# Four key result buffers and a re-ordered projection stage in an attention and feed-forward layer

**Profile.** One profiled execution on the slowest core, in us unless ns is written; L12 is line 12 of the kernel. 1 busy time (PEld: TensorE's weight loads), 2 busy tenths in 40 slices (PEclk: granted clock), 3 DMA queues, 4 the chain that ended last, 5 costly groups with the idle time before them and its releaser, 6 DMA issues.

```text
span 2177.3 us, 43761 instructions; the slowest of 8 cores (2164.6 to 2177.3 us)
## 1 busy us (share of the span) xinstructions
PE 1979.4 (91%) x14220; PEld 1008.0 (46%) x14220; DVE 1281.7 (59%) x2291; ACT 1592.5 (73%) x1796; POOL 167.4 (8%) x265
## 2 busy tenths in 40 slices
PE   4699999999986999999999899899999887899998
PEld 2244444444433455555545555455554333444443
DVE  4456565656544656756666576566563524677675
ACT  2154554554627999999999899898999997555551
POOL 2000110110100000000000000000000000111110
PEclk9899999999998999999999999999999999999999
DMA  9577796895744152442522514424327502544441
GB/s 223 130 242 236 231 295 193 251 285 186 235 145 151 64 180 69 127 136 84 171 69 88 179 60 137 151 79 130 123 74 184 180 1 72 170 148 162 156 145 58
DMA packets 122630, 326.76 MB, mean 150 GB/s; under 512 B 10928, under 2 KB 47920, under 8 KB 118832
## 3 DMA queue, kind: packets, MB, share of 16 engines
q1 hardware_dynamic: 84352, 202.32, 30.0%
q0 software_dynamic: 38064, 121.65, 18.8%
HBM read 235.84 MB, written 96.47 MB: 153 GB/s over the span
## 4 chain that ended last, share of the span: by engine, by line
PE 55%; DVE 14%; ACT 13%; issue 9%; DMA 8%; DVEq 1%; ACTq 0%; POOL 0%; SPq 0%; POOLq 0%
ACT Pb L994 9%; PE pb L617 9%; PE psS L721 8%; PE psS L582 7%; PE pb L747 6%; PE pb L750 6%; PE pb L766 6%; DMA wfb<-WpT 3%; DMA wfb<-WfT 2%; DMA K_dram<-kr 2%; PE pb L775 2%; PE pb L839 2%; ACT hT L1004 1%; PE psS L566 1%; PE pb L751 1%
## 5 line engine op out<-in xcount | busy, mean ns | idle before, releaser
L994 ACT ACTIVATE Pb<-psS,bias 128x1024 bf16<-128x1024 f32 x1088 | 1112.4, 1141 | 58.0 <-PE psS L723 43.4
L721 PE MATMUL psS<-Q_sb,Ksb 64*128 64x512 bf16 (+3 forms) x1280 | 411.9, 346 | 58.4 <-ACT Pb L994 43.4
L723 PE MATMUL psS<-Q_sb,Ksb 64*128 64x512 bf16 (+3 forms) x1280 | 419.4, 352 | 0.0
L747 PE MATMUL pb<-Pb,Vsb 64*128 64x512 bf16 (+3 forms) x1280 | 333.9, 346 | 11.5 <-DVE ey L1228 10.7
L748 PE MATMUL pb<-Pb,Vsb 64*128 64x512 bf16 (+3 forms) x1280 | 335.5, 349 | 0.0
L750 PE MATMUL pb<-Pb,Vsb 64*128 64x512 bf16 (+3 forms) x1280 | 331.5, 346 | 3.7 <-DVE Pb L1284 2.4
L751 PE MATMUL pb<-Pb,Vsb 64*128 64x512 bf16 (+3 forms) x1280 | 333.7, 349 | 0.0
L766 PE MATMUL pb<-xn,wfc 64*128 64x512 bf16 x1024 | 305.1, 381 | 31.2 <-DVE zst L1258 31.2
L775 PE MATMUL pb<-xn,wfc 64*128 64x512 bf16 x1024 | 305.5, 382 | 0.0
L1284 DVE TENSOR_TENSOR Pb<-Pb,masks 128x512 bf16<-128x512 bf16 (+1 forms) x320 | 117.2, 367 | 233.2 <-ACT Pb L994 232.5
L721 PEld LDWEIGHTS psS<-Q_sb,Ksb 64*128 64x128 bf16 x1280 | 110.5, 93 | 307.5 <-issue 280.7
(11 more groups left out here) (127 smaller groups left out, 2667.6 us busy)
## 6 DMA issues: line engine op xcount, KB each, us to landing
xt<-x_kv SPq DMA_DIRECT2D x64, 512.0 KB, 9.2
z_dram<-zst SPq DMA_DIRECT2D x128, 256.0 KB, 3.4
zb<-z_dram POOLq DMA_DIRECT2D x64, 512.0 KB, 5.1
V_dram<-Vst SPq DMA_DIRECT2D x16, 1536.0 KB, 15.3
Vsb<-V_dram SPq DMA_DIRECT2D x32, 768.0 KB, 7.8
tab<-tabk SPq DMA_DIRECT2D x16, 1024.0 KB, 8.0
K_dram<-kr SPq DMA_DIRECT2D x64, 256.0 KB, 5.8
gt<-WfT POOLq DMA_DIRECT2D x32, 512.0 KB, 8.1
```

Source lines behind the costliest of these rows:

```text
L721: e.matmul(b[:, o:o + w], Ksb[0:64, 128 * kc:128 * (kc + 1)], Q_sb[0:64, qc + 128 * a:qc + 512], start=True, stop=True)
L723: mm = e.matmul(b[:, 512 + o:512 + o + w], Ksb[64:128, 128 * kc:128 * (kc + 1)], Q_sb[64:128, qc + 128 * a:qc + 512], start=True, stop=Tru ...
L747: e.matmul(oA, wA[0:64], pA[0:64], start=first, stop=last)
L994: e.activation(out=Pb[G % 5][:], in_=psS[G % 2][:], func=AF.Exp, scale=0.125, bias=bias8[:, q:q + 1]).then_inc(s_ex, 1)
```

**Timings so far.**

| what | value |
|---|---|
| median of 3 runs | 2186.19 us (2183.66 to 2289.87) |
| profiled execution, its own time | 2178.87 us |
| its span | 2177.3 us (cores 2164.6 to 2177.3) |
| busy: TensorE, ScalarE, VectorE | 1979.4, 1592.5, 1281.7 us (91%, 73%, 59%) |
| TensorE busy in 0 to 140 us | 92.5 us |
| TensorE busy in 140 to 200, 200 to 260, 260 to 320 us | 59.58, 56.50, 59.52 us |
| DMA share in 15 to 30, 30 to 45, 45 to 60, 60 to 80, 80 to 100 us | 1.16, 1.09, 1.05, 0.98, 0.22 |
| first key projection of the second group starts | 60.42 us |
| values of the first group: start, end | 85.32, 104.7 us |
| values of the last group: start, end | 631.17, 649.6 us |
| TensorE waits after unit 0 for VectorE's copy `ey` (L1228) | 10.7 us, to 675.7 us |

**Task.**

```python
xn = layernorm(x)                                  # no weights
Q = xn @ Wq + bq;  K = xn @ Wk + bk;  V = xn @ Wv + bv
Q, K = rope(Q, K)                                  # even/odd pairs over the whole width
ctx = causal softmax attention, 16 heads of 64     # scores / sqrt(64)
s = ctx @ Wo + bo
h = layernorm(gelu(xn @ ternary(W_fc).T)) * ln_w + ln_b
g = silu(h @ ternary(W_proj).T)
y = x + s * g
```

**Patch.**

`kr` gets two more tiles, so a rotation waits for the store of four projections before and not of two. In the first group norms come one projection later. The values of the first group are made between the keys of the second. In the middle groups each transpose and its copy come one projection later, next to other neighbours. In the last group the odd value projections use kA and kB, and the norms come later. VectorE's `proj_over` moves from step 10 to step 26.

```diff
+    kr += [sbA(f"kr{i}", [128, 1024], BF16) for i in (2, 3)]
-    q_ko = [S("q_ko0"), S("q_ko1")]
+    q_ko = [S(f"q_ko{i}") for i in range(4)]
...
+    def v_banks(g, sub):
+        return (kA, kB) if g == NG - 1 and sub % 2 else (v0[:], v1[:])
...
         def store_k(g, p):
-                        in_=kr[n % 2][:].rearrange("p (r c) -> p r c", r=2)).then_inc(q_ko[n % 2], 16)
+                        in_=kr[n % 4][:].rearrange("p (r c) -> p r c", r=2)).then_inc(q_ko[n % 4], 16)
...
         def project_v(g, sub):
-            if v:
+            if g == NG - 1:
+                e.wait_ge(s_vev, 2 * (v - 1) if sub else 2 * v)
+            elif v:
                 e.wait_ge(s_vev, 2 * v)
...
-                for half, bank in ((0, v0), (1, v1)):
+                for half, bank in enumerate(v_banks(g, sub)):
...
-        for p in range(4):
-            project_k(0, p)
-            if p == 1:
-                e.wait_ge(q_c0, 16 * 3)
-            if p:
-                norms(KU(0, p - 1), p - 1, ku)
+        project_k(0, 0)
+        project_k(0, 1)
+        project_k(0, 2)
+        e.wait_ge(q_c0, 16 * 3)
+        norms(KU(0, 0), 0, ku)
+        project_k(0, 3)
+        norms(KU(0, 1), 1, ku)
         for sub in range(4):
             transpose_x(1, sub)
+        norms(KU(0, 2), 2, ku)
         norms(KU(0, 3), 3, ku)
         for p in range(4):
             project_k(1, p)
...
                 norms(KU(1, p - 1), p - 1, ku)
-        for sub in range(4):
-            project_v(0, sub)
+            project_v(0, p)
         for sub in range(4):
             transpose_x(2, sub)
             project_v(1, sub)
...
             project_k(g, 1)
+            project_v(g, 1)
             transpose_x(g + 1, 0)
-            project_v(g, 1)
             e.wait_ge(s_uk, 2 * g)
             norms(KU(g, 0), 0, ku)
+            project_k(g, 2)
             transpose_x(g + 1, 1)
-            project_k(g, 2)
             norms(KU(g, 1), 1, ku)
+            project_v(g, 2)
             transpose_x(g + 1, 2)
-            project_v(g, 2)
+            project_k(g, 3)
             transpose_x(g + 1, 3)
-            project_k(g, 3)
             norms(KU(g, 2), 2, ku)
             project_v(g, 3)
...
         g = NG - 1
-        for p in range(4):
-            project_k(g, p)
-            if p == 1:
-                e.wait_ge(s_uk, 2 * g)
-            norms(*((KU(g, p - 1), p - 1, ku) if p else (KU(g - 1, 3), 3, ku)))
+        project_k(g, 0)
+        norms(KU(g - 1, 3), 3, ku)
+        project_k(g, 1)
+        project_k(g, 2)
+        e.wait_ge(s_uk, 2 * g)
+        norms(KU(g, 0), 0, ku)
+        project_k(g, 3)
+        norms(KU(g, 1), 1, ku)
         project_q(3, 0)
+        norms(KU(g, 2), 2, ku)
+        project_q(3, 1)
         norms(KU(g, 3), 3, ku)
-        project_q(3, 1)
         project_q(3, 2)
...
+            if G == 1:
+                e.wait_ge(s_vev, 8 * NG)
...
         def rotate_k(g, p):
             n = 4 * g + p
-            if n >= 2:
-                e.wait_ge(q_ko[n % 2], 16 * (n // 2))
-            rotate(KU(g, p), p, g + g // 4, kr[n % 2][:].rearrange("p (k t) -> p k t", k=2))
+            if n >= 4:
+                e.wait_ge(q_ko[n % 4], 16 * (n // 4))
+            rotate(KU(g, p), p, g + g // 4, kr[n % 4][:].rearrange("p (k t) -> p k t", k=2))
...
         for G in range(NSTEP):
             u, q, s, parts = STEPS[G]
-            if G == G0[1]:
+            if G == 26:
                 proj_over(e)
```

More of the change, by code:

```diff
@@ L347, in proj_over @@
         e.wait_ge(s_gd, 3)
-        e.wait_ge(q_ko[0], 16 * 32)
-        e.wait_ge(q_ko[1], 16 * 32)
+        for i in range(4):
+            e.wait_ge(q_ko[i], 16 * NG)
         e.wait_ge(q_vo[0], 16 * 8)
@@ L443, in sync_program @@
                 store_v(NG - 1)
+            for i in range(4):
+                e.wait_ge(q_ko[i], 16 * 4 * (r + 1))
             for i in range(2):
-                e.wait_ge(q_ko[i], 16 * 8 * (r + 1))
                 e.wait_ge(q_vo[i], 16 * 2 * (r + 1))
@@ L615, in project_v @@
             for fc in range(8):
-                for half, bank in ((0, v0), (1, v1)):
-                    mm = e.matmul(bank[:], xnT[g % 2][:, fc * 512 + sub * 128:fc * 512 + (sub + 1) * 128],
+                for half, bank in enumerate(v_banks(g, sub)):
+                    mm = e.matmul(bank, xnT[g % 2][:, fc * 512 + sub * 128:fc * 512 + (sub + 1) * 128],
                                   Wv_sb[:, fc * D + 512 * half:fc * D + 512 * (half + 1)],
@@ L916, in copy_v @@
                 e.wait_ge(q_vo[g % 2], 16 * (g // 2))
-            for half, bank in ((0, v0), (1, v1)):
+            for half, bank in enumerate(v_banks(g, sub)):
                 dst = Vst[g % 2][:].rearrange("p (q c k d) -> p q c k d", q=8, c=4, k=3)
                 e.copy(out=dst[:, 4 * half:4 * half + 4, sub, 0:3:2, :],
-                       in_=bank[:].rearrange("p (q k d) -> p q k d", q=4, k=2)).then_inc(s_vev, 1)
+                       in_=bank.rearrange("p (q k d) -> p q k d", q=4, k=2)).then_inc(s_vev, 1)
         def gabs(j):
@@ L940, in scalar_program @@
         rstd(2)
+        copy_v(0, 0)
         for p in range(1, 4):
             copy_qk(KU(1, p), p, (kA, kB), bkc)
-        for sub in range(4):
-            copy_v(0, sub)
+            copy_v(0, p)
         for sub in range(4):
@@ L954, in scalar_program @@
             copy_qk(KU(g, 1), 1, (kA, kB), bkc)
+            copy_v(g, 1)
             copy_x(g + 1, 0)
-            copy_v(g, 1)
-            copy_x(g + 1, 1)
             gabs(js[1])
             copy_qk(KU(g, 2), 2, (kA, kB), bkc)
+            copy_x(g + 1, 1)
+            copy_v(g, 2)
             copy_x(g + 1, 2)
-            copy_v(g, 2)
-            copy_x(g + 1, 3)
             gabs(js[2])
             copy_qk(KU(g, 3), 3, (kA, kB), bkc)
+            copy_x(g + 1, 3)
             copy_v(g, 3)
```

**After the run.** Faster: a run takes 1.5% less time than it did.

The kernel after the change takes 2152.32 us (median) where the kernel before took 2185.05 us; the ratio is 0.9851, 95% interval 0.9829 to 0.9874, so it is 1.5% faster. The profiled execution's span fell from 2177.3 to 2150.0 us. In some runs of most kernels here one die was disturbed; ratios, and times called undisturbed, leave those out.

The account below looks back on a forecast made before the run. The prediction took TensorE to bound the projections once loads are in, with DMA engines full at the start to about 80 us. Savings of 15 + 8 + 2 = 25 us off about 2184 gave 2159 us, range 2147 to 2172.

Parts of the forecast that it names:

- 15 at the start: Start: four buffers end rotation waits, alternating banks hide copies; projections and norms end near 90 us, not 105; 15 us off.
- 8 in the middle: Middle groups: transposes waited 11.1 us for normalised rows; one projection (3.45 us) later they should find them; 8 us off.
- 2 in the last group: Last group: four banks remove nearly all of 2.5 us of copy waits, one norm costs 0.4; 2 us off.
- TensorE busy 99% of the middle: Middle: once loads are in, TensorE sets the time of the projections, being busy 99% there.
- the keys of the second group at 54 us: Start: with four buffers rotations no longer wait, so these keys start at about 54 us and not 60.4.
- the first values near 62: Start: the first value projection needs Wv, issued at about 5 us and 56.5 us on the way; starts near 62.
- The four buffers: Start: two key result buffers made VectorE wait 25.7 us for stores; with four, rotations no longer wait.
- 7.4 us for copies of values: Start: TensorE lost 7.4 us in values waiting for their own two banks to be copied; alternating banks hide the copies.
- The later hand-over of VectorE: After unit 0: brings nothing; TensorE's 10.7 us wait hangs on a weight tile loaded after GpSimd's unchanged hand-over.
- The strongest objection: Later transposes delay x loads, TensorE waits 2 us or more in 13 groups, start stays bound by DMA queues: 2195 us.

**Why the prediction was right, and which terms were off.**

The prediction gave 25 us off, made of 15 at the start, 8 in the middle and 2 in the last group, and 2159 us. The kernel took 2152.32 us, 33 us off; the traces show 12.8, 16.4 and 2.5 us as medians over the cores, and 9.4, 16.1 and 2.5 us from the slowest core of one to that of the other. So the start was put 2 to 6 us too high and the middle 8 too low. Where the sum of 25 us came near, 27.3 us between the spans of the two slowest cores, it was by luck, since these two errors ran against each other.

**Main cause.** About half of the gain is the middle groups: each transpose of the next group's rows comes one projection later, so it no longer waits for VectorE to normalise the row. With only that order put back, the middle went from 452.5 to 467.9 us (468.9 before the change) and the kernel from 2152 us to between 2162 and 2165. The groups behind a query projection, three of thirteen, carry 14.7 of the 16.1 us on the slowest core: VectorE is late there since it first rotates four queries and takes the statistics of four row blocks, and such a group took 36.5 to 36.8 us and takes 31.7.

**The term that was too small.** The prediction took 8 us for the middle, from 11.1 us of waits for the normalised rows. All 11.1 us went and 1.4 us of waits for copies of keys came, so TensorE was idle for 10.1 us less. The other 6.0 us of the slowest core's 16.1 are busy time, 458.5 us before and 452.5 after with the same products: the prediction left out what a wait does to TensorE's clock. In the first of those three groups the granted clock was 0.50 (1.2 of 2.4 GHz) behind a wait of 3.44 us, and the next transpose and value projection took 1.7 us more than at full clock. The Trainium skill ("TensorE: Matmul & The Clock Gate", section "Wait — 56ns, not 53.3ns?") gives 426.7 ns from one matmul of 512 columns to the next at the lower level and 215.7 ns at the higher. The trace agrees: 16 value matmuls in 3.45 us are 0.216 us each at clock 1.00, and weight loads of the first keys, made right after idle time, start 0.42 to 0.43 us apart. The prediction had also called TensorE busy 99% of the middle. That holds for two of its three windows there (59.58 and 59.52 of 60 us); the third, with 56.50, held one of these groups, and over the whole middle it was 97.6%.

**The start was a little too high, and half right in its reason.** The prediction put the keys of the second group at 54 us (median measured 55.1), the first values near 62 (61.4 to 65.5) and the end of those values at 90, where they ended at 90.2 to 96.0, median 92.4. What is shown to do the work there is the alternation of keys and values: with the values of the first group behind the keys again, the start took 103.3 us and not 93 to 95. The four buffers, which the prediction told of first, do little for the time beside this order. With two of them the start took 95.2 us, 0.2 to 2.3 us more than with four: TensorE waited 6.8 to 11.0 us in a norm, and by then Wv had landed, while with four buffers it waited 0.5 to 6.8 us for Wv. Removing a wait in front of a load that was still under way moved the wait to the load. Of the 7.4 us for copies of values, counted as removed, 3.5 us stayed: they lie in the values of the second group, whose order was not changed.

**What the start fell short by.** On two of the cores, the slowest among them, a wait grew to 6.4 us that was at most 2.8 us before. The norm of the first keys of the second group waits for VectorE's maximum, and this stood behind statistics that wait for x rows (17.2 us in all on that core). Behind it the granted clock was 0.50 for some us, and the next value projection took 5.53 and not 3.62 us. With the statistics moved behind the maximum no core had the wait, and the longest start was 94.2 us in place of 98.3. But with the statistics left in place another kernel with the same start had at most 1.9 us of it and a longest start of 93.4 us, so what that move is worth isn't shown, and the kernel's time did not show it beyond its spread. The wait for pieces of Wk grew as well, from 1.0 to 4.5 us on the slowest core, and from 0 to 4.9 us before to 2.8 to 6.1 us after on the complete ones.

**The last group** gained 2.5 us where 2 were predicted: the odd value projections use the banks of the keys, and the waits for copies (2.5 us) are gone.

**The later hand-over of VectorE brings nothing that shows,** as predicted. Put back to step 10, it left the wait after unit 0 at 10.8 us (10.7 after) and the ratio at 0.9841 beside 0.9851. That the wait hangs on the first ternary operation was shown too: with it moved from step 10 to step 36 the wait vanished, and the stretch from the last value product to VectorE's copy went from 21.9 to 13.9 us. Here the hand-over stood in front of an operation whose weight tile is loaded only after GpSimd's own hand-over, so moving VectorE's alone left the end of the wait where it was.

**The strongest objection did not come true:** later transposes might have held back the loads of x. In the middle VectorE waited 2.2 us for x rows after and 2.1 before, TensorE not at all. The 2195 us given for it had no sum behind it; 13 waits of 2 us are 26 us.

**What stays open.** The norms one projection later in group 0 were not tried alone, nor four buffers in the old order. The stage with the values put back behind the keys still took 4.5 us less than before the change (103.3 and 107.8), and how this splits between those two isn't known.

**What to carry to other kernels.**

When TensorE waits some us in a stretch that is otherwise full, look at the granted clock of the next few us: the wait costs its own length and can then cost what the lower clock takes. Here work that waited for nothing, put in front of the waiting instruction, won both. Before you buy buffers for a wait near the start, look up when the next load lands, for here the wait went there.

**What the runs showed of the hardware.**

The same wait does not always cost the clock. On the six complete cores before the change, groups 4, 8 and 12 were passed 18 times, each with one wait of 3.08 to 3.45 us for the normalised row. Five of them took 34.8 to 35.2 us, twelve 36.4 to 36.9 and one 37.9, beside 31.7 without the wait. So a wait of this length costs its own length, or in two cases of three some 1.7 us more, and which it is changes from core to core and from group to group. The slowest core before the change had the longer form all three times. Group 8 on core 3 and then on core 2, before the change:

```profile
364.02 0.61 PE L566 MATMUL psS<-identb,xnb 128*128 128x128 bf16 x8 [3.09 <-DVE xnb L1076]
364.47 3.62 PE L617 MATMUL pb<-Wv_sb,xnT 128*128 128x512 bf16 x16
...
363.04 0.61 PE L566 MATMUL psS<-identb,xnb 128*128 128x128 bf16 x8 [3.08 <-DVE xnb L1076]
363.49 5.30 PE L617 MATMUL pb<-Wv_sb,xnT 128*128 128x512 bf16 x16
```

The work is the same and the waits differ by 0.01 us. In the 3 us from the first of these transposes on (364 to 367 us on core 3, 363 to 366 us on core 2), the granted clock is 1.00 on core 3 and 0.63 on core 2.
